# Idle products ahead, statistics by two, routing over three steps and own banks for the last tiles

**Trace summary.** One profiled execution on the slowest core, in us unless ns is written; L12 is line 12 of the kernel. 1 busy time (PEld: TensorE's weight loads), 2 busy tenths in 40 slices (PEclk: granted clock), 3 DMA queues, 4 the chain that ended last, 5 costly groups with the idle time before them and its releaser, 6 DMA issues.

```text
span 284.4 us, 5661 instructions
## 1 busy us (share of the span) xinstructions
PE 258.9 (91%) x1661; PEld 232.1 (82%) x1661; DVE 164.7 (58%) x516; ACT 136.1 (48%) x353; POOL 128.8 (45%) x158
## 2 busy tenths in 40 slices
PE   0889998998999997899999989999999999999935
PEld 0868787897799885688999987888888888899935
DVE  0567566997687679635697633343343333336981
ACT  0265355774666634544332224666665666643400
POOL 9412136763234222567767720655656656540000
PEclk9999999999999997999999999999999999999977
DMA  6999900000000001998246644666555542228922
GB/s 201 395 383 334 106 1 0 3 1 2 0 0 2 1 0 10 370 353 336 102 116 205 191 136 126 184 183 204 182 166 171 153 137 85 76 74 307 387 120 74
DMA packets 28254, 41.81 MB, mean 147 GB/s; under 512 B 7009, under 2 KB 21090, under 8 KB 27970
## 3 DMA queue, kind: packets, MB, share of 16 engines
q1 hardware_dynamic: 22176, 24.23, 28.6%
q0 software_dynamic: 3792, 10.43, 9.9%
q10 hardware_dynamic: 2258, 6.82, 6.9%
HBM read 24.82 MB, written 18.77 MB: 153 GB/s over the span
## 4 chain that ended last, share of the span: by engine, by line
PE 75%; DVE 13%; ACT 4%; issue 3%; DMA 2%; POOL 2%; SPq 0%; DVEq 0%; ACTq 0%
PE quad L772 14%; PE quad L713 12%; PE result L583 9%; PE result L727 8%; PE result L784 7%; PE quad L560 5%; PE turned L766 4%; DMA attn_w<-in_wk 2%; DVE probs L1108 2%; PE turned L713 2%; PE turned L574 2%; PE quad L778 2%; PE quad L506 1%; PE result L531 1%; PE turned L531 1%
## 5 line engine op out<-in xcount | busy, mean ns | idle before, releaser
L494 POOL DMA_INDIRECT results<-expert_bufs,keep x47 | 45.1, 959 | 43.0 <-ACT expert_bufs L1006 43.0
L772 PE MATMUL quad<-we_sb,expert_bufs 128*128 x188 | 48.5, 380 | 0.3 <-ACT expert_bufs L993 0.3
L420 POOL TENSOR_TENSOR probs<-probs,srec 128x616 f32<-128x616 f32 x16 | 19.5, 1217 | 62.2 <-DVE srec L1122 62.2
L583 PE MATMUL result<-vo_sb,pt_sb 128*128 128x256 f32 (+1 forms) x160 | 39.7, 397 | 3.5 <-DVE x_all L1151 1.7
L1395 DVE TENSOR_TENSOR expert_bufs<-expert_bufs,quad 128x128 f32<-128x128 f32 x47 | 13.5, 287 | 48.2 <-ACT expert_bufs L999 48.2
L453 POOL DMA_INDIRECT tokens_by_expert<-rows,pos x32 | 33.2, 1038 | 11.1 <-issue 7.7
L583 PEld LDWEIGHTS result<-vo_sb,pt_sb 128*128 128x128 f32 (+1 forms) x160 | 30.5, 197 | 9.4 <-issue 2.3
L772 PEld LDWEIGHTS quad<-we_sb,expert_bufs 128*128 128x128 f32 x188 | 32.0, 190 | 3.0 <-issue 0.6
L713 PE MATMUL quad<-x2t_high,wsi_high 128*128 128x256 f32 x112 | 32.1, 287 | 0.0
L713 PE MATMUL quad<-x2t_high,wsi_low 128*128 128x256 f32 x112 | 31.7, 283 | 0.0
L713 PE MATMUL quad<-low,wsi_high 128*128 128x256 f32 x112 | 31.4, 280 | 0.0
(11 more groups left out here) (190 smaller groups left out, 587.6 us busy)
## 6 DMA issues: line engine op xcount, KB each, us to landing
we_sb<-in_w_expert ACTq DMA_DIRECT2D x4, 1536.0 KB, 8.8
expert_bufs<-tokens_by_expert SPq DMA_DIRECT2D x47, 130.0 KB, 2.2
tokens_by_expert<-filler SPq DMA_DIRECT2D x1, 3968.0 KB, 25.4
tokens_by_expert<-tokens_by_expert SPq DMA_DIRECT2D x16, 130.0 KB
rows<-results SPq DMA_DIRECT2D x4, 512.0 KB, 7.5
we_sb<-results SPq DMA_DIRECT2D x4, 512.0 KB, 8.1
x_all<-in_x SPq DMA_DIRECT2D x3, 512.0 KB, 10.5
out_x<-x_all SPq DMA_DIRECT2D x3, 512.0 KB, 6.0
```

The costliest lines, as they stand in the source:

```text
L420: pool.tensor_tensor(p3, p3, srec[:, par, :].unsqueeze(2).to_broadcast([P, H, M]), ALU.mult).then_inc(S["probs_set"], 1)
L494: pool.indirect_dma_start(results_dram, bass.IndirectOffsetOnAxis(keep[:, t, 0:1].bitcast(U32), 0), ys[:, t % YS_RING, :], None).then_inc( ...
L583: last = mm(result_x, pt_sb[0:KEYS[c], c, :], vo_sb[0:KEYS[c], t // TB, c, :], start=(c == 0), stop=(c == KC - 1))
L772: last = mm(quad[:, 0, t % 2, 0:2 * P], xst[:, t % 2, k, :], we_flat[:, bass.ds(off + k * 2 * P, 2 * P)], start=(k == 0), stop=(k == KD - 1))
```

**Old kernel.**

| what | value |
|---|---|
| time, median of 3 runs | 285.93 us (285.46 to 286.85) |
| profiled execution, time and span | 286.5 us, 284.4 us |
| TensorE busy | 258.9 us, 91% of the span |
| VectorE, ScalarE, GpSimd busy | 164.7, 136.1 and 128.8 us |
| chain of waits, by engine | TensorE 75%, VectorE 13%, ScalarE 4%, issue 3%, DMA 2%, GpSimd 2% |
| TensorE's granted clock, 7 to 14, 105 to 115 and 260 to 284.4 us | 1.00, 0.83 and 0.86 |
| TensorE busy in 37 to 75 us | 34.51 of 38 us |
| TensorE busy in 105 to 135 us | 26.53 of 30 us |
| TensorE busy in 260 to 284.4 us | 17.06 of 24.4 us |

**Task.**

```python
x = x + xattn(layernorm(x), ctx, Wq, Wk, Wv, Wo, bo)      # 8 heads of 64, 77 keys
xn = layernorm(x)
gates = softmax(xn @ Wg.T); scores, inds = top_k(gates, 2)
scores = scores / sum(scores)
h = silu(xn @ We_gate[e].T) * (xn @ We_up[e].T)           # 16 experts, hidden 128
y = sum over the two chosen experts of scores * (h @ We_down[e].T)
shared = silu(xn @ Ws_gate.T) * (xn @ Ws_up.T) @ Ws_down.T   # hidden 512
x = x + y + sigmoid(xn @ Wsg.T) * shared
```

**Change tried.** Five things are changed. TensorE multiplies a constant 128 x 128 tile 72 times before its first weights are waited for. The statistics of the first norm for tiles 8 to 15 are taken two tiles in a step over two steps instead of four in one step, and what follows from them moves a step later. The choice of the experts of the first eight tiles, their ranks and weights are spread over three steps; the logits of tiles 8 to 11 and the ranks use banks of the scores that are free by then, and the first two slices of the shared network run inside the last steps of attention (four slices come earlier in the order). The last two tiles' sums of the shared network get banks of `turned` and don't wait for earlier sums to be added. At the end, VectorE adds the choices of the third group after the last slice of the shared network.

```diff
-    LOGITS_AT = (6, 10, T - 1)
+    LOGITS_AT = (6, 10)
     TURNED_AT = (7, 11)
     RANKS_AT = T - 2
+    WARM = 72
...
                     quad[:, 1, last, :], quad[:, 1, 1 - last, :])[m % 6]
+
+        def out_bank(t):
+
+            return turned[:, t % 2, :] if t >= T - SG else result[:, t % 2, :]
...
+            pool.memset(warm_sb[:, :], 1.0).then_inc(S["warm_set"], 1)
             pool.memset(kt_sb[:, :, :, :, :], 0.0).then_inc(S["blocks_cleared"], 1)
...
                     normalize(t + 2, t % 2)
-                if t == 1:
-                    rstd_first(2, 2 * G4, 3 * G4)
-                if t == 5:
-                    rstd_first(3, 3 * G4, T)
                 if t == T - 1:
...
                     rstd(t - 1)
+                if t in (1, 5):
+                    rstd_first(2 + t // G4, 2 * G4 + t - 1, 2 * G4 + t + 3)
                 if t < SPLIT_STEPS:
...
+            pe.wait_ge(S["warm_set"], 1)
+            for n in range(WARM):
+                mm(result[:, 1, 0:P], warm_sb[:, :], warm_sb[:, :], start=True, stop=True)
             pe.wait_ge(S["kv_w_in"], 32)
...
                     turn_x(t + 4)
-                if t >= 6:
+                if t in LOGITS_AT or t in TURNED_AT:
                     pe.wait_ge(S["x2t_low_set"], t - 2)
...
                     turn_logits(TURNED_AT.index(t), result_1)
-                if t == RANKS_AT:
-                    pe.wait_ge(S["consts_set"], 1)
-                    ranks(0, result_1[:, 0:R8 * E])
+                if t == T - 3:
+                    pe.wait_ge(S["shifted"], T - 1)
+                    shared_in(0, (0,))
+                if t == T - 2:
+                    shared_in(0, (1,))
+                if t == T - 1:
+                    pe.wait_ge(S["shifted"], T)
+                    pe.wait_ge(S["x2t_low_set"], T - G4)
+                    logits(2, quad[:, 1, 0, :])
                 attend(t)
...
                 if t == RANKS_AT:
-                    pe.wait_ge(S["ranked"], 1)
+                    pe.wait_ge(S["consts_set"], 1)
+                    pe.wait_ge(S["shifted"], T)
+                    ranks(0, quad[:, 1, 1, 0:R8 * E])
                 if t >= 2:
...
                     n = g * SG + t
-                    if n >= 2:
+                    if 2 <= n < T - SG:
                         pe.wait_ge(S["shared_added"], n - 1)
...
                         for a, b in PASSES:
-                            last = mm(result[:, t % 2, 0:D], hs[:, g % 2, a, j, t * P:(t + 1) * P], wso[b][:, j, :],
+                            last = mm(out_bank(n)[:, 0:D], hs[:, g % 2, a, j, t * P:(t + 1) * P], wso[b][:, j, :],
                                       start=(j == 0 and (a, b) == PASSES[0]), stop=(j == SJ - 1 and (a, b) == PASSES[-1]))
...
-            pe.wait_ge(S["shifted"], T)
-            shared_in(0, (0,))
+            pe.wait_ge(S["lt_set"], TG - 1)
+            shared_in(0, (2,))
             turn_xn2(T - 2)
...
             turn_logits(TG - 2, turned[:, 1, :])
-            shared_in(0, (1,))
+            pe.wait_ge(S["ranked"], 1)
+            shared_in(0, (3,))
             turn_xn2(T - 1)
-            shared_in(0, (2,))
             pe.wait_ge(S["x2t_low_set"], T)
             logits(TG - 1, turned[:, 0, :])
-            shared_in(0, (3,))
+            shared_in(1, (0,))
             pe.wait_ge(S["lg_set"], TG - 1)
             turn_logits(TG - 1, turned[:, 1, :])
-            shared_in(1)
+            shared_in(1, (1, 2, 3))
             shared_out(0)
...
                     xt_out(t + 4)
-                if t == RANKS_AT:
-                    gap_tanh(0)
                 if t in LOGITS_AT:
                     logits_out(LOGITS_AT.index(t), result[:, 1, :])
+                if t == T - 1:
+                    logits_out(TG - 2, quad[:, 1, 0, :])
                 if t >= 2:
...
                 if t == RANKS_AT:
+                    gap_tanh(0)
                     nc.scalar.activation(silu_seed[:, :], exponent[:, :], ACT.Silu)
...
                 second = 1 <= t <= T
+                if t == T - 1:
+                    weights(0)
                 if softmax:
...
                     best(0)
+                if t == RANKS_AT - 1:
                     choose_first(0)
-                if t == RANKS_AT - 1:
+                if t == RANKS_AT:
                     second_best(0)
...
                     norm2_offset(t - 2)
+                if t in (2, 6):
+                    norm1_offset(2 + t // G4, 2 * G4 + t - 2, 2 * G4 + t + 2)
                 if second:
...
                 if t == RANKS_AT:
-                    add_regions(0, result_1[:, 0:R8 * E])
+                    count_before(0)
+                    add_regions(0, quad[:, 1, 1, 0:R8 * E])
                     positions(0)
-                    weights(0)
-                    count_before(0)
                 if t + 4 < T:
                     xt_rest(t + 4)
-                if t == 0:
-                    norm1_var(2 * G4, 3 * G4, norm1_stats(2 * G4, 3 * G4))
-                if t == 1:
-                    norm1_offset(2, 2 * G4, 3 * G4)
-                if t == 4:
-                    norm1_var(3 * G4, T, norm1_stats(3 * G4, T))
-                if t == 5:
-                    norm1_offset(3, 3 * G4, T)
+                if t in (0, 4):
+                    norm1_stats(2 * G4 + t, 2 * G4 + t + 2)
+                if t in (1, 5):
+                    norm1_var(2 * G4 + t - 1, 2 * G4 + t + 3, norm1_stats(2 * G4 + t + 1, 2 * G4 + t + 3))
...
                 dve.wait_ge(S["down_in_ps"], t + 1)
-                v.scalar_tensor_tensor(x_all[:, t, :], result[:, t % 2, 0:D], sgate[:, t:t + 1],
+                v.scalar_tensor_tensor(x_all[:, t, :], out_bank(t)[:, 0:D], sgate[:, t:t + 1],
                                        x_all[:, t, :], ALU.mult, ALU.add).then_inc(S["shared_added"], 1)
...
             add_shared(2 * NG_FIRST + 1)
+            shared_h(n0 + 8)
             add_choices(1)
-            shared_h(n0 + 8)
             shared_h(n0 + 9)
             shared_h(n0 + 10)
-            add_choices(2)
             shared_h(n0 + 11)
             hs_rest(n0 + 11)
+            add_choices(2)
             add_choices(3)
```

More of the change, by code:

```diff
@@ L185, in build @@
         keep = sb("keep", [P, ET, 2])
+        warm_sb = sb("warm", [P, P], BF16)
         silu_seed = sb("silu_seed", [P, 1])
@@ L252, in build @@
             xst_in_ps xst_set gu_in_ps esg_set eh_set eht_in_ps eht_set y_in_ps ys_set kept
-            first_added combined out_stored""".split()
+            first_added combined out_stored warm_set""".split()
         S = {n: sem(n) for n in names}
```

**After the run.** The kernel now needs 3.2% less time.

The changed kernel takes 276.5 us (median of 4 runs, 275.58 to 278.9) against 285.93 us (median of 4, 285.46 to 286.85): the ratio is 0.9676, with a 95% interval of 0.9629 to 0.9722. The profiled execution took 275.61 us, its span is 273.9 us against 284.4. TensorE's busy time is 259.3 against 258.9 us, but 6.92 us of the later figure are the idle products. Without them it is 252.4 us, so the span lost 6.5 us of TensorE's busy time on the same products and 4.0 us in which it had none of them to work on.

A forecast was written before the change was run, and what follows sets the result against it. The prediction saw a chain of stages with different limits, changed at three places on the chain of waits plus a small fourth. Savings of 1.2 + 1.0 + 2.5 + 4.3 = 9.0 us gave 276.9 us, between 273.5 and 280.0.

The forecast's parts named there:

- the start: First sixteen products on TensorE: idle products end before the weights land, so they run at the later pace; 1.2 us counted.
- the attention steps: VectorE's four statistics in one go (1.32 us) hold up everything behind them, twice; two a step save about 1 us.
- the routing: Last three attention steps: shared slices fill TensorE's gaps, 3.5 us in all; scatters may hand back part, 2.5 us kept.
- the end: Last 24 products, with own banks, run before the last choices are added; last addition 282.00 to about 277.7, saving 4.3 us.
- the gaps: Last three attention steps, TensorE waiting for VectorE: 1.7 us for slow products and about 2 us idle, 3.5 in all.
- The strongest way to the slower side: Choosing and ranking delay scatters by 8 us, moved additions hold the end: about 288 us; chance of slower 0.02.

**Why the prediction was right in sum and wrong in two terms.**

The forecast was 276.9 us; 276.5 was measured. Its sum was 1.2 us at the start, 1.0 in the attention steps, 2.5 in the routing and 4.3 at the end, 9.0 in all. The two profiled spans differ by 10.5 us and show 0.9, 3.55, 3.0 and 3.0. So two terms were sized wrong in opposite ways: the attention steps gave 2.55 us more than counted, the end 1.3 us less. That the sum came within half a microsecond of the measured median is partly luck.

The main cause of the gain is that time lost on the chain of waits was taken away in four stages, and that little of it was handed back. The largest part, once the longer stores at the end are counted, is in the first seven attention steps: 39.91 us before, 36.36 after.

**The start was right.** Idle products on TensorE ahead of the first weights bring the first sixteen products from 3.95 to 2.37 us. With the idle products alone the kernel took 284.23 us against 286.4. By the two profiled executions about 0.8 us of it is the start; the prediction counted 1.2, and 0.44 us went into a wait for the next weights. A further 0.99 us comes from ten products of attention that took 4.11 us at half the full clock before and 2.43 us at the full clock here, behind the same wait, and about half a microsecond from the last 24 products, which took 4.61 us instead of 5.12. The unchanged kernel's own runs differ by about 0.8 us with their mean clock, so these two parts can't be put down to the idle products.

**The attention steps were mis-sized.** Here the change splits the statistics of four tiles into two and two. The prediction priced only the four statistics in one go, 1.32 us, twice, and counted 1 us because two a step move the same work. It missed that the change also takes the root and the offset of the first norm a step later. In the kernel before, VectorE stood 2.0 us twice, at the offset, for a root that GpSimd took behind the normalisation of a tile (0.97 us behind 1.22 us on the chain of waits). With only the root and the offset moved, and the statistics left as they were, the seven steps took 37.24 us, 2.67 less; the splitting is worth the other 0.88 us in the whole. With only the statistics split they took 37.44 us: 1.11 us came from the splitting itself, and the rest because one of the two waits, moved by a step, fell into a place where TensorE had more to do. So the size of the statistics was about right, and the wait that was left out is worth some 2.5 us. It stood in the chain of waits: the rows of GpSimd between two rows of VectorE.

**The routing was right in size, and only partly in its reason.** The prediction said that shared slices fill the gaps of the last attention steps and that the ten products of 4.11 us go back to 2.4. With the routing alone that stretch lost 3.08 us; with the routing but without the early slices it still lost 2.03. So by the traces the slices are worth about 1 us. The clock that didn't fall is worth about 1 us too (0.99 with the idle products alone), and the rest, about 1 us, goes to VectorE's spread work. This split is worked out from single traces, and the clock's part can also come and go in the unchanged kernel. Of the 3.5 us that the prediction saw in the gaps it took 1 off because GpSimd's scatters might hand part back. They did so, but for less: in the changed kernel three scatters stand on the chain of waits ahead of a root of the second norm, and TensorE waits 0.86 us there instead of 0.53. With the routing alone the second tile of experts also waited 0.18 us for scattered rows.

**The end was over-sized.** The last 24 products get their own banks and run ahead of the last additions of choices. The prediction took the last addition from 282.00 to 277.7, 4.3 us, and left the stores at their length. Measured from the start of the expert stage, the last addition ends 3.84 us sooner and not 4.3, since the last choices, whose additions were moved, end 0.75 us later than before (104.46 us after that start, against 103.71). The last three stores, which before were issued apart, now come together, and the last takes 3.20 us to the end of the span instead of 2.40. That leaves 3.0 us. With this part alone the kernel took 283.34 us, 3.1 less, and its span fell by 3.4 us, 0.3 of it an earlier start of the attention steps. The mechanism was right: the 24 last products run while the choices are added. They also run at the granted clock of 1.00 there, where they ran at 0.50 behind a wait of 4.43 us before.

The strongest way to the slower side, that choosing and ranking delay the scatters by 8 us, didn't come about. The parts alone can't simply be added: 0.99 us of the clock is contained in both the idle products and the routing.

What stays open: the four runs of the changed kernel spread from 275.58 to 278.9 us, more than those of any part alone, and the slowest has the lowest mean granted clock (0.987 against 0.992 to 0.995). The stretches above are those of the run that took 275.61 us, and of a run of before that took 286.5 us; why the clock fell in some runs and not in others isn't shown.

**What to carry to other kernels.**

When an engine that runs in order waits on a small result of another engine, the price is the queue ahead of that result: here an offset of 0.04 us stood for a normalisation of 1.22 us and a root of 0.97 us. Taking it a step later cost nothing that the traces show. To size such a change, add up the waits by the line that waits, and not only the busy time of the instruction that is moved, and take the sum as an upper bound: the two waits were 4.0 us together, and moving them gave 2.67. And when a last product group is freed, look at what then becomes last: here it was the stores, which take back 0.8 us of 3.84.

**What the runs showed of the hardware that was not expected.**

The same wait of TensorE, 1.62 us, was followed by a granted clock of 0.50 in the kernel before, in those with the end, the offset or the statistics alone (ten products in 4.11 us), and by 1.00 in the kernel with idle products ahead (2.43 us), some 100 us after these had ended. A clock of 0.50 is the lower of its two levels, 1.2 GHz. So such a fall is not fixed by the wait's length alone. The mean granted clock of nine runs of the kernel before went from 0.982 to 0.993, with about 0.8 us between the runs at either end, and of four runs with the idle products it was 0.993 or 0.994. A difference of about 1 us can therefore come or go without a change that aims at it. The granted clock column read 1.00 between 8 and 12 us, where the first products took 0.25 us each against 0.15 later; it doesn't show the slow pace at a start.
